# Output projection of a convolution layer on split halves, with convolution fills and tanh steps moved

## The edit

The folded weight wcf is kept as two float32r halves, wch and wcl, made in the setup (wcf itself then lies in the buffer of the setup's statistics). For each chunk ScalarE copies y to its high half yh (step Ohi), VectorE subtracts to get the low half yl (step Olo, behind the first mask a0), and the output projection is three products of halves for each of 8 tiles. The square is made in place in yb behind Olo. Units x0 to x8 move one filling place ahead on TensorE, ScalarE and VectorE, and the tanh of each tile becomes a unit of its own (h0 to h7) on ScalarE.

```diff
--- before.py
+++ after.py
@@ -74,7 +74,8 @@
         RW = 3
-        wcf = sb("wcf", [P, NZ, C])
+        wch = sb("wch", [P, NZ, C], F32R)
+        wcl = sb("wcl", [P, NZ, C], F32R)
         bias_bc = sb("bias_bc", [P, C])
@@ -108,6 +109,7 @@
             gx = sb0("gx", [P, 2, KC, L])
+            wcf = gx[:, 0].rearrange("p k n -> p (k n)").rearrange("p (d n) -> p d n", n=C)
             gst = sb0("gst", [P, KC, 2, 6])
@@ -118,6 +120,7 @@
             p_m = c0.enter_context(nc.semaphore("setup_ones"))
+            fold_out, fold_hi = c0.enter_context(nc.semaphore("fold_out")), c0.enter_context(nc.semaphore("fold_hi"))
             win_hi, win_lo = c0.enter_context(nc.semaphore("win_hi")), c0.enter_context(nc.semaphore("win_lo"))
@@ -187,6 +190,9 @@
                     nc.scalar.copy(bn[:, 3, :], gps[0][:, :]).then_inc(a_s, 1)
+                    for dk in range(NZ):
+                        act.wait_ge(fold_out, dk + 1)
+                        nc.scalar.copy(wch[:, dk, :], wcf[:, dk, :]).then_inc(fold_hi, 1)
 
@@ -231,8 +237,11 @@
                         v.wait_ge(t_s, dk + 2)
-                        nc.vector.scalar_tensor_tensor(wcf[:, dk, :], gps[dk][:, :], rmsw[:, dk:dk + 1], bn[:, 3, :], ALU.mult, ALU.mult)
+                        nc.vector.scalar_tensor_tensor(wcf[:, dk, :], gps[dk][:, :], rmsw[:, dk:dk + 1], bn[:, 3, :], ALU.mult, ALU.mult).then_inc(fold_out, 1)
                     nc.vector.tensor_copy(gsm[:, 0, :], cmv[:, :, :, 0].rearrange("p b k -> p (b k)")).then_inc(d_s, 1)
+                    for dk in range(NZ):
+                        v.wait_ge(fold_hi, dk + 1)
+                        nc.vector.tensor_tensor(wcl[:, dk, :], wcf[:, dk, :], wch[:, dk, :].bitcast(F32), ALU.subtract)
                     v.wait_ge(t_s, 10)
@@ -285,7 +294,8 @@
         yb = sb("yb", [P, NZ, P])
-        sq = sb("sq", [P, NZ, P])
+        yh = sb("yh", [P, NZ, P], F32R)
+        yl = sb("yl", [P, NZ, P], F32R)
         rr = sb("rr", [P, 4])
@@ -298,19 +308,19 @@
         PE_FILL = {(0, "F1"): "z0 z1", (0, "F2"): "z2 n0 n1", (0, "F3"): "z3 n2 n3 z4", (0, "F4"): "z5 z6", (0, "F5"): "z7",
-                   (1, "F2"): "b0 b1 b2 b3", (1, "F4"): "dt", (1, "F5"): "x0 dT",
-                   (2, "F1"): "x1", (2, "F2"): "x2", (2, "F3"): "cs x3", (2, "F4"): "x4", (2, "F5"): "x5",
-                   (3, "F1"): "x6", (3, "F2"): "t3 x7", (3, "F3"): "x8"}
-        ACT_ORDER = "e0 e1 a0 Osq bd F1 a1 F2 a2 F3 a3 F4 F5".split()
+                   (1, "F2"): "b0 b1 b2 b3", (1, "F4"): "dt x0", (1, "F5"): "dT x1",
+                   (2, "F1"): "x2", (2, "F2"): "x3", (2, "F3"): "cs x4", (2, "F4"): "x5", (2, "F5"): "x6",
+                   (3, "F1"): "x7", (3, "F2"): "t3 x8"}
+        ACT_ORDER = "e0 e1 a0 F0 Ohi Osq bd F1 a1 F2 a2 F3 a3 F4 F5".split()
         ACT_FILL = {(0, "F1"): "z0 z1", (0, "F2"): "z2", (0, "F3"): "n0 n1 z3 z4", (0, "F4"): "z5 n2 n3 z6", (0, "F5"): "z7",
-                    (1, "F2"): "b0 b1 b2 b3", (1, "F4"): "dt", (1, "F5"): "x0",
-                    (2, "F1"): "x1 p1", (2, "F2"): "x2", (2, "F3"): "cs x3", (2, "F4"): "x4", (2, "F5"): "we x5",
-                    (3, "F1"): "x6", (3, "F2"): "x7", (3, "F3"): "x8", (3, "F5"): "xe"}
-        DVE_ORDER = "Oyg xa xb gb ce a0 F0 a1 F1 a2 F2 Orv a3 Ores F3 sa F4".split()
+                    (1, "F2"): "b0 b1 b2 b3", (1, "F4"): "dt x0", (1, "F5"): "x1",
+                    (2, "F0"): "h0", (2, "F1"): "x2 h1 p1", (2, "F2"): "x3 h2", (2, "F3"): "cs x4 h3", (2, "F4"): "x5 h4", (2, "F5"): "we x6",
+                    (3, "F0"): "h5", (3, "F1"): "x7 h6", (3, "F2"): "x8 h7", (3, "F4"): "xe"}
+        DVE_ORDER = "Oyg xa xb gb ce a0 Olo F0 a1 F1 a2 F2 Orv a3 Ores F3 sa F4".split()
         DVE_FILL = {(0, "F0"): "gn", (0, "F1"): "z0 z1", (0, "F2"): "z2 n0 n1", (0, "F3"): "z3 n2 n3 z4", (0, "F4"): "z5 z6 z7",
-                    (1, "F1"): "b0 b1 b2 b3", (1, "F4"): "dT",
-                    (2, "F0"): "x0", (2, "F1"): "p1 x1", (2, "F2"): "x2", (2, "F3"): "cs x3", (2, "F4"): "x4",
-                    (3, "F0"): "x5", (3, "F1"): "x6", (3, "F2"): "t3 x7", (3, "F3"): "x8", (3, "F4"): "xe"}
+                    (1, "F1"): "b0 b1 b2 b3", (1, "F4"): "x0 dT",
+                    (2, "F0"): "x1", (2, "F1"): "p1 x2", (2, "F2"): "x3", (2, "F3"): "cs x4", (2, "F4"): "x5",
+                    (3, "F0"): "x6", (3, "F1"): "x7", (3, "F2"): "t3 x8", (3, "F3"): "xe"}
         POOL_ORDER = "s0 xw Ot dec F1 Or F2".split()
@@ -366,14 +376,14 @@
         dveB = Count(sem("dve_b"), per_chunk("xa", "xb", "gm", "bt", "ce", "m0", "m1", "m2", "m3"))
-        dveO = Count(sem("dve_o"), per_chunk("sa", "yg", "rv", "o1", "o2"))
+        dveO = Count(sem("dve_o"), per_chunk("sa", "yg", "lo", "rv", "o1", "o2"))
         act_names = {"dt": ["dts"], "xe": [f"th{ND-1}"]} | {f"n{c}": [f"tn{c}"] for c in range(CH)} | {f"b{k}": [f"xf{k}", f"hi{k}"] for k in range(KC)}
-        act_names |= {f"x{d}": [f"raw{d}", f"cv{d}"] + ([f"th{d-1}"] if d else []) for d in range(ND)}
+        act_names |= {f"x{d}": [f"raw{d}", f"cv{d}"] for d in range(ND)} | {f"h{d}": [f"th{d}"] for d in range(ND - 1)}
         actA = Count(sem("act_a"), sum((act_names.get(u, []) for u in flat(ACT_ORDER, ACT_FILL)), []))
...
         actB = Count(sem("act_b"), per_chunk("E0", "E1", "n0", "x0", "bd0", "bd1", "n1", "x1", "n2", "x2", "n3", "x3"))
-        actO = Count(sem("act_o"), per_chunk("sq"))
+        actO = Count(sem("act_o"), per_chunk("hi", "sq"))
         poolA = Count(sem("pool_a"), sum(([f"ve{c}", f"r{c}", f"nu{c}", f"nm{c}"] for c in range(CH)), []))
@@ -540,11 +550,11 @@
                         settle(pool, spare[1])
-                        poolO.inc(nc.gpsimd.tensor_tensor(sq[:, 0:4], sq[:, 0:4], sq[:, 4:8], ALU.add), f"t4_{c}")
+                        poolO.inc(nc.gpsimd.tensor_tensor(yb[:, 0:4], yb[:, 0:4], yb[:, 4:8], ALU.add), f"t4_{c}")
                         poolO.wait(pool, t, f"t4_{c}")
-                        poolO.inc(nc.gpsimd.tensor_tensor(sq[:, 0:2], sq[:, 0:2], sq[:, 2:4], ALU.add), f"t2_{c}")
+                        poolO.inc(nc.gpsimd.tensor_tensor(yb[:, 0:2], yb[:, 0:2], yb[:, 2:4], ALU.add), f"t2_{c}")
                         poolO.wait(pool, t, f"t2_{c}")
-                        poolO.inc(nc.gpsimd.tensor_tensor(sq[:, 0], sq[:, 0], sq[:, 1], ALU.add), f"t1_{c}")
+                        poolO.inc(nc.gpsimd.tensor_tensor(yb[:, 0], yb[:, 0], yb[:, 1], ALU.add), f"t1_{c}")
                     if s == "Or":
@@ -698,12 +708,14 @@
                         free(u, at, mode)
-                        mm = nc.tensor.matmul(out[:, 0:2], sq[:, 0], ones[:, 0:2], start=True, stop=True)
+                        mm = nc.tensor.matmul(out[:, 0:2], yb[:, 0], ones[:, 0:2], start=True, stop=True)
                     if s == "Oout":
-                        dveO.wait(pe, t, f"yg_{c}")
+                        dveO.wait(pe, t, f"lo_{c}")
                         free(u, at, mode)
                         for d in range(NZ):
-                            mm = nc.tensor.matmul(out[:, :], yb[:, d, :], wcf[:, d, :], start=(d == 0), stop=(d == NZ - 1))
+                            nc.tensor.matmul(out[:, :], yh[:, d, :], wch[:, d, :], start=(d == 0), stop=False)
+                            nc.tensor.matmul(out[:, :], yh[:, d, :], wcl[:, d, :], start=False, stop=False)
+                            mm = nc.tensor.matmul(out[:, :], yl[:, d, :], wch[:, d, :], start=False, stop=(d == NZ - 1))
                     peO.inc(mm, f"{s[1:]}_{c}")
@@ -762,6 +774,8 @@
                         tanh_a(t, p, ND - 1)
+                    elif n[0] == "h":
+                        tanh_a(t, p, int(n[1:]))
                     else:
@@ -775,8 +789,6 @@
                         actA.inc(nc.scalar.activation(cv[:, d % 3], bank("A", n)[:, :], ACT.Identity, bias=cb[:, d:d + 1], scale=cw[:, d, 3:4]), f"cv{d}")
-                        if d:
-                            tanh_a(t, p, d - 1)
 
@@ -815,10 +827,13 @@
                     y = yb[:, :, :].rearrange("p d i -> p (d i)")
+                    if s == "Ohi":
+                        dveO.wait(act, t, f"yg_{c}")
+                        prev(peO, act, t, "out", c)
+                        actO.inc(nc.scalar.copy(yh[:, :, :].rearrange("p d i -> p (d i)"), y), f"hi_{c}")
                     if s == "Osq":
-                        dveO.wait(act, t, f"yg_{c}")
-                        prev(peO, act, t, "ss", c)
-                        actO.inc(nc.scalar.activation(sq[:, :, :].rearrange("p d i -> p (d i)"), y, ACT.Square), f"sq_{c}")
+                        dveO.wait(act, t, f"lo_{c}")
+                        actO.inc(nc.scalar.activation(y, y, ACT.Square), f"sq_{c}")
 
@@ -978,10 +993,13 @@
                         peB.wait(v, t, f"d3_{c}")
-                        prev(peO, v, t, "out", c)
-                        prev(actO, v, t, "sq", c)
+                        prev(peO, v, t, "ss", c)
                         dveZ.wait(v, t, f"zs{NZ-1}")
```

(4 more changed lines are left out.)

## The computation

```python
zxbcdt = jnp.einsum('blc,dc->bld', xn, in_proj_w)            # z | xBC | dt
conv = lax.conv_general_dilated(xBC..., window 4, causal)    # 1152 channels
xBC = jax.nn.silu(conv + conv1d_b)                           # xh | B | C
dt = jax.nn.softplus(dt + dt_bias)
...                                                          # scan over the tokens: y
y = y + D * xh
y = y * jax.nn.silu(z)
y = y * lax.rsqrt(jnp.mean(y * y, -1, keepdims=True) + EPS) * rms_w
out = jnp.einsum('bld,cd->blc', y, out_proj_w)
c = jnp.einsum('bchw,oc->bohw', img, conv2d_w) + conv2d_b    # then batch norm, relu
x = x + relu(c)
```

## Where the time went without the edit

| what | before |
|---|---|
| time, median of 3 runs | 5150.43 us (5146.94 to 5152.26) |
| the profiled execution's time, and its span | 5147.95 us, 5146.1 us |
| TensorE, weight loads, VectorE, ScalarE, GpSimd busy | 82%, 57%, 55%, 33%, 18% |
| 1420 to 2060 us, four blocks of the first layer: TensorE, VectorE, ScalarE, GpSimd busy | 572.58, 394.12, 258.83, 147.82 of 640 us |
| mean granted clock of TensorE in that stretch | 0.93 |
| L706, the output projection: matmul records | 1024, mean 600 ns |

### Profiler output for the unedited kernel

One profiled execution on the slowest core, in us unless ns is written; L12 is line 12 of the kernel. 1 busy time (PEld: TensorE's weight loads), 2 busy tenths in 40 slices (PEclk: granted clock), 3 DMA queues, 4 the chain that ended last, 5 costly groups with the idle time before them and its releaser, 6 DMA issues. The chain is left out here.

```text
span 5146.1 us, 63190 instructions
## 1 busy us (share of the span) xinstructions
PE 4225.6 (82%) x19160; PEld 2947.5 (57%) x19160; DVE 2843.7 (55%) x5096; ACT 1699.9 (33%) x2714; POOL 937.9 (18%) x1049
## 2 busy tenths in 40 slices
PE   2799899889898889889857777777772299999998
PEld 1556566566566656656535444555441177777776
DVE  5566665666665666666534444444446555555553
ACT  1334443344443443444321111111110044444443
POOL 3122222222222222222200000000001122222221
PEclk8799999999999999999978878888885599999999
DMA  8222222222222222222120011101111145555553
GB/s 300 87 85 89 75 91 79 86 93 77 87 79 92 82 83 86 89 77 89 46 72 29 36 45 48 45 29 46 38 40 54 55 144 150 150 150 151 150 151 78
DMA packets 162308, 454.90 MB, mean 88 GB/s; under 512 B 21752, under 2 KB 24136, under 8 KB 161568
## 3 DMA queue, kind: packets, MB, share of 16 engines
q1 hardware_dynamic: 143536, 401.94, 22.3%
q0 software_dynamic: 18416, 48.55, 4.4%
HBM read 371.48 MB, written 79.44 MB: 88 GB/s over the span
## 5 line engine op out<-in xcount | busy, mean ns | idle before, releaser
L596 PE MATMUL ring<-xnh,wt 128*128 128x512 f32 x1152 | 513.7, 446 | 67.2 <-ACT ce L793 39.6
L970 DVE TENSOR_TENSOR es<-es,gm 128x512 f32<-128x512 f32 x256 | 253.0, 994 | 531.6 <-ACT es L803 531.6
L597 PE MATMUL ring<-xnl,wt 128*128 128x512 f32 x1152 | 484.1, 420 | 0.0
L598 PE MATMUL ring<-xnh,wt 128*128 128x512 f32 x1152 | 480.9, 417 | 0.0
L706 PE MATMUL ring<-wcf,yb 128*128 128x512 f32 x1024 | 457.4, 600 | 0.0
L932 DVE SCALAR_TENSOR_TENSOR cv<-raw,cw,cv 128x512 f32<-128x512 f32 x432 | 352.0, 815 | 31.2 <-ACT cv L777 3.8
L596 PEld LDWEIGHTS ring<-xnh,wt 128*128 128x128 f32 x1152 | 237.1, 206 | 194.1 <-issue 98.4
L1857 ACT CAST wdh<-wdr 128x1024 fp32r<-128x1024 f32 x176 | 184.1, 1048 | 470.8 <-PE psD L1842 286.4
L706 PEld LDWEIGHTS ring<-wcf,yb 128*128 128x128 f32 x1024 | 190.6, 191 | 215.6 <-issue 215.6
L1927 DVE TENSOR_TENSOR wdl<-wdr,wdh 128x1024 fp32r<-128x1024 f32 x176 | 215.3, 1225 | 177.9 <-ACT wdh L1857 177.9
L1955 DVE TENSOR_TENSOR al<-av,ah 128x512 fp32r<-128x512 f32 (+1 forms) x176 | 121.8, 692 | 325.6 <-ACT ah L1874 325.6
(11 more groups left out here) (308 smaller groups left out, 8359.3 us busy)
## 6 DMA issues: line engine op xcount, KB each, us to landing
wt<-win_split SPq DMA_DIRECT2D x288, 512.0 KB, 3.2
wdr<-in_w_down SPq DMA_DIRECT2D x176, 512.0 KB, 3.7
wur<-in_w_up SPq DMA_DIRECT2D x32, 682.5 KB, 5.3
rows<-xrow SPq DMA_DIRECT2D x64, 272.0 KB, 2.1
gx<-in_x_ch SPq DMA_DIRECT2D x8, 2048.0 KB, 14.6
xc<-in_x_ch SPq DMA_DIRECT2D x16, 1024.0 KB, 5.2
xres<-in_x_tok SPq DMA_DIRECT2D x64, 256.0 KB, 3.5
tokens<-xres SPq DMA_DIRECT2D x64, 256.0 KB, 2.1
```

Source lines behind the costliest of these rows:

```text
L596: nc.tensor.matmul(out[:, :], wt[:, s, 0, q], xnh[:, i, :], start=(i == 0), stop=False)
L597: nc.tensor.matmul(out[:, :], wt[:, s, 0, q], xnl[:, i, :], start=False, stop=False)
L598: mm = nc.tensor.matmul(out[:, :], wt[:, s, 1, q], xnh[:, i, :], start=False, stop=(i == KC - 1))
```

## Timing with the edit

Change in run time: +1.4%.

The changed kernel takes 5219.34 us (median of 4 runs, 5213.63 to 5225.73) against 5149.27 us before (4 runs): ratio 1.0136, 95% interval 1.0119 to 1.0154. It is 70 us slower, where 80 us faster was forecast.

What follows compares the result with a forecast made beforehand. The prediction took TensorE to set the pace in the first layer. It summed -90 (projection), -85 (fills and tanh) and +95 (late bd) to about -80 us: 5070 us, 8 times in 10 between 4965 and 5165.

Steps and rivals of the forecast that it cites:

- The shorter output projection: First layer, TensorE: a chunk's projection falls from 7.1 to about 5.7 us, 1.4 us saved in 64 chunks, about -90 us.
- TensorE sets the pace: First layer: TensorE works through one fixed order of steps with few idle gaps, so its time bounds the layer.
- The moved convolution fills and tanh: TensorE's waits around the convolutions: 5 to 6 us less in each of 16 blocks, about -85 us, a little from the clock.
- The late bd: ScalarE copies bd after waiting for y's lower half: product with bd delayed, 6 us lost in a block, +95 us.
- The way to the other side: Product with bd stalls 3 us in all four chunks, clock falls: over 13 us a block, near 5200 us; slower 0.18.

## Looking back

### Why the prediction was wrong

**The main cause.** The kernel became 70 us slower because ScalarE squares y in place and copies bd only after the square. The square may not overwrite y before VectorE has made y's low half from it, and VectorE makes that half behind ce and the first mask; so TensorE's product with bd waited 211.7 us for bd between 200 and 2600 us, 4.6 us on average in 46 chunks, where it had waited 40.3 us for VectorE's ce before. With bd copied ahead of the square and nothing else changed the kernel took 5061.4 us instead of 5219.3; with a square that goes to a buffer of its own and does not wait for the low half it took 5079.4.

**The shorter output projection, forecast as -90 us.** This step of the prediction missed by most. The length of the step on TensorE was sized rightly (7.1 to 5.7 us a chunk), and it was wrong to book it as time saved. With the convolution fills and tanh moved and the projection left in float32 the kernel took 5076.0 us. With the projection on halves beside that it took 5079.4 us where the square had a buffer of its own, and 5061.4 us where bd was copied ahead of the square: the shorter projection, with the high and low halves to be made for it, brought nothing measurable in the one and 15 us in the other. From the moved fills alone to the square in its own buffer TensorE's busy time fell by 85 us (4194.1 to 4109.3 us) and the span did not; from 200 to 2480 us its waits for masks rose from 22.7 to 93.2 us and those for rr, the scale made from the sum of the squares, from 4.5 to 25.2 us. While the long projection ran, ScalarE and VectorE were making what comes behind it; a shorter one ends before they do. The premise that failed is that TensorE sets the pace, taken from its few idle gaps (busy for 572.58 of 640 us before): right behind this projection the masks were only just in time. How much of the 91 us is the shorter cover and how much the 1.2 to 1.7 us that VectorE spends on each low half was not measured apart; with bd copied ahead of the square, where GpSimd's sums come later, the waits for masks were 49.4 us and TensorE waited 37.5 us for the sums instead. No run made the low half earlier on VectorE, ahead of ce and the mask.

**The moved convolution fills and tanh, forecast as -85 us.** Right, and a little large: alone they brought 71 us (5147.2 to 5076.0 us). TensorE's wait for ScalarE's ce at chunk heads (39.6 us) and that for xs (29.9 us) left the list, while the product's wait for VectorE's ce grew (40.3 to 59.2 us). The granted clock from 780 to 2060 us rose from 0.92 and 0.93 in its two halves to 0.95, and the same matmuls kept TensorE busy for 4194.1 us instead of 4225.6 us: some 31 us of the 71 are faster matmuls, the rest idle time.

**The late bd, forecast as +95 us.** The mechanism was right and so was its time in a chunk: bd was expected 9.2 to 9.7 us after yb's start, and the product with it began after 9.6 us. The size was wrong: taking the tie away gave 140 us, and copying bd first 158 us, of which 72 us are TensorE's busy time for the same matmuls (4166.6 to 4094.5 us). I had expected 3.5 us lost in one chunk of a block and 1 to 2 us in the other three, absorbed in part. The trace of four chunks in a row shows stalls of 6.3 us in the second, where no projection stands between the first mask's step and the product, of 2.1 and 5.3 us in the third and fourth with one projection there, and none in the first with two. The clock then falls as well: after a wait of 5.34 us the product's 16 matmuls took 3.78 us at a granted clock of 0.50, the lower of its two levels; in the next chunk, without a wait for bd, they took 1.95 us at 1.00. The way to the other side that the prediction named, near 5200 us through this wait and the clock behind it, is what happened, though in three of the four chunks.

**The sum.** -71 us for the fills, about 0 for the halves (+3 us, within the spread of the runs), +140 us for the tie make +72 us; measured was +70 us. These are three steps on one path from the kernel before to the changed one, so they must nearly add up. The check that is independent of them is the halves with the tie but without the moved fills: 143.5 us slower than before, and with the -71 us also +72 us.

**Two sizes in these rows.** Eight float32 matmuls took 7.1 us, 0.88 us each, against 0.23 us from one float32r matmul to the next. The Trainium skill, in FP8 and Floating Point Precision, TensorE Precision Notes, says that a true float32 matmul takes four passes. The trace agrees in size, 0.88 us being 3.8 times 0.23 us. An estimate from that page's figure, taking a float32r matmul as one such pass, is that three products of halves save at best a quarter; they saved a fifth. The first mask took 1.76 us with GpSimd's sums running beside it, before:

```profile
1527.23 2.25 POOL L543 TENSOR_TENSOR sq<-sq 128x512 f32<-128x512 f32 x1
1528.27 1.76 DVE L970 TENSOR_TENSOR es<-es,gm 128x512 f32<-128x512 f32 x1
```

It took 0.68 us where the late square had put them off (1411.47 us after). The Trainium skill, in GPSIMD Engine Reference, 1. Specifications, says that GpSimd's SBUF interfaces contend with VectorE's instructions that have two SBUF inputs. The trace agrees.

### What to carry to other kernels

Before an engine's step is booked as a saving, read what the other engines do under its cover and when the next step's input is ready: a shorter step brings only as much time as the inputs of the next step are ready ahead of it. When an operation is made in place to save a buffer, list who must have read that buffer first, and then what stands behind the operation in the same engine's order; here reusing 4 KB a partition cost 140 us, and letting the square and the copy behind it change places took the loss away. Put the copy that the fullest engine waits for ahead of work that waits itself.

### What the runs showed that was not expected

Delaying a step sped up another engine: with the squares summed later, VectorE's masks fell from a mean of 994 to 739 ns (253.0 to 189.2 us in all), with the same operation and shape. They took 739 to 750 ns in the three kernels whose sums come late and 888 to 994 ns in the three whose sums come early. And the kernel with bd copied ahead of the square, where the sums come late and TensorE waits 37.5 us for them, was the fastest of all (5061.4 us), ahead of the one whose square does not wait for the low half (5079.4 us) and whose sums run beside the masks again; that this contention is the whole of the 18 us between the two was not tested.
